# A recommendation tower: two lines of ids spread by TensorE, and one last block of 64 samples with one-tile large layers

## The chip, the cores and the metric

One core of one Trainium2 chip runs the whole kernel. The metric is the device time of one execution in microseconds (us); the value before is the median of three runs. Engine names follow the profile: PE is TensorE's matmul side, PEld its weight loads, DVE VectorE, ACT ScalarE, POOL GpSimd, SP the queue of SyncE.

## The reference

512 samples have 26 categorical features each. Every feature looks up a row of 128 numbers in its own table; a 27th row is the dense input. All pairs of the 27 rows of a sample are multiplied (351 dot products), and these with the dense row go through three layers:

```python
e = jnp.stack([tbl_0[ids[:, 0]], ..., tbl_25[ids[:, 25]]], axis=1)
combined = jnp.concatenate([e, r_dense_x[:, None, :]], axis=1)
interact = jnp.einsum('bfd,bgd->bfg', combined, combined)
z = interact[:, _TRIU_I, _TRIU_J]
h = jnp.concatenate([z, r_dense_x], axis=1)
h = jnp.maximum(h @ W_top1 + b_top1, 0.0)      # 479 -> 512
h = jnp.maximum(h @ W_top2 + b_top2, 0.0)      # 512 -> 256
y = h @ W_top3                                 # 256 -> 1
```

## The kernel before

**Two ways to look up.** Sixteen features are gathered: 64 indirect DMAs of 128 rows each, issued one after the other by GpSimd (line 306), each for 8 samples. Their row numbers come from `ids_raw`, the first DMA of SP, through two DVE instructions (L318, L321). Ten features are looked up as one-hot products: the ids of a feature, copied to all 128 partitions by a broadcast DMA (`hot_raw`, 256 KB each, L265 and for the first one L379), are shifted on ACT (L390); DVE compares them per chunk of 128 table rows into a 0/1 mask (L331); PE multiplies the mask with the chunk, once with a rounded high part of the table (cut by ACT at L401, multiplied at L479) and once with the low rest (made by DVE at L340, multiplied at L485). That is 86 chunks in 43 pieces of two, each piece four matmuls of 512 columns. A ring of 14 masks lies between DVE and PE. The first two tables come in halves by DMAs of their own.

**Interactions.** The gathered rows are transposed on PE (L495, a step is four gathers, the last three steps have 2, 1 and 1) and copied by ACT to `emb` (L414), which holds 32 rows for each sample, of which 27 are used and the padding is set to zero by DVE at the start (L315). Steps 0 to 7 are multiplied two samples at a time (L512), steps 8 to 17 one by one (L518). DVE merges each step's result (L346, L348).

**Layers.** The samples are worked on in blocks of 128, 128, 128, 64, 32 and 32. For each block DVE and ACT spread the merged products to `z` (two quadrants each, eight copies of line 235 on each engine), PE does layer 1 (L537, 512 outputs, 4 x 4 products), DVE and ACT apply the first rectifier to half of the partitions each (L356, L422), PE does layer 2 (L555), ACT the second rectifier (L433), PE layer 3 (L563), and ACT copies the result to `y` (L441): once for samples 0 to 255, once for 256 to 479, once for the last 32. `TILES1` and `TILES2` say into how many column tiles a product of 128 output rows is cut: 2 means two matmuls of 64 rows each with weights of 64 columns, for the same 128 outputs. All these matmuls are fp32, which the trace shows as two records each.

**The order.** All engines run lists that a planner in the file makes when the kernel is built (`jobs`, `plan`). It gives each job an engine, a duration, what it needs and an earliest time, and then takes again and again the job that can start first, among equals the one with the longest remaining chain behind it. `FIRST_BY` moves a job by hand in that comparison; it is empty before. Where PE would stand idle for long the planner puts blank matmuls (`fill`, L571). Before the first piece PE runs 14 blank matmuls (L575). A layer 2 of a block other than the first and the last waits for the rectifier of layer 2 of the block before it (L548) and for the finished copies to `y` (L550).

Of the kernel before, what the change touches and what calls it, by code (L numbers as in the profile page):

```python
# [12 lines left out]
P = 128  # L13
# [26 lines left out]
PAIRED = range(0, 8)  # L40
# [6 lines left out]
BLOCK_AT = [0, 128, 256, 384, B - 2 * PAD, B - PAD, B]  # L47
BLOCKS = len(BLOCK_AT) - 1
BN = 128
Y_AT = [0, 256, B - PAD, B]  # L50
TILES1 = [2] * BLOCKS
TILES2 = [2] * (BLOCKS - 1) + [4]
# [5 lines left out]
WARM = 14  # L58
# [4 lines left out]
MASK_RING = 14  # L63
# [40 lines left out]
def y_of(n):  # L104
    return next(i for i in range(len(Y_AT) - 1) if BLOCK_AT[n] < Y_AT[i + 1])

def last_block_of_y(i):
    return max(n for n in range(BLOCKS) if y_of(n) == i)
# [6 lines left out]
def tower(nc, table, gather_ids, hot_tables, hot_ids, x_t, x_rows, second, w1, w2, b2, w3, out):  # L116
    with ExitStack() as ctx:
# [16 lines left out]

        hot_raw = sb("hot_raw", [P, TABLE_RING, B], I32)
# [10 lines left out]
        merged_pairs = sb("merged_pairs", [P, len(PAIRED_GROUPS), PAIR, MERGED], F32)  # L146
# [13 lines left out]
        p_1 = pb("p_1", [P, L_RING, 512], F32)  # L160
# [10 lines left out]
        iota_done = sem("iota_done")  # L171
        zeroed = sem("zeroed")
# [65 lines left out]
        def l1_columns(n, c, end):  # L238

            return p_1[:, n % L_RING, c * BN:end * BN].rearrange("p (c n) -> p c n", n=BN)[:, :, 0:block_samples(n)]  # L240

        def l2_columns(n, m):

            bank = p_2 if n < BLOCKS - 1 else p_t[:, STEPS % T_RING]
            return bank[:, m * BN:m * BN + block_samples(n)]

        def l3_columns(i, first, end):

            bank = p_2 if i < len(Y_AT) - 2 else p_t[:, STEPS % T_RING]
            return bank[0:1, 256 + first - Y_AT[i]:256 + end - Y_AT[i]]  # L250
# [8 lines left out]
        def _(sp):  # L259
            sp.dma_start(ids_raw[:], gather_ids).then_inc(ids_in, 16)  # L260
            sp.dma_start(tab[:, 0, half(0, 0)], hot_tables[0][:, half(0, 0)]).then_inc(tab_in[0], 16)
            for e in range(1, NH):
                if e >= TABLE_RING:
                    sp.wait_ge(hot_ids_ready, e - TABLE_RING + 1)
                sp.dma_start(hot_raw[:, e % TABLE_RING, :], hot_ids[:, e, :]).then_inc(hot_ids_in[e], 16)  # L265
# [23 lines left out]
            sp.wait_ge(y_ready, len(Y_AT) - 1)  # L289
# [4 lines left out]
        def _(pool):  # L294
            for i, n in enumerate(SIZES):
# [4 lines left out]
                                    base=0, pattern=[[-1, P]], channel_multiplier=1).then_inc(identity_ready, 1)  # L300
            pool.wait_ge(ids_ready, 1)
# [9 lines left out]
        def _(dve):  # L311
            nc.vector.memset(blank[:], 0.0).then_inc(blank_ready, 1)
            dve.wait_ge(iota_done, len(SIZES))
            nc.vector.tensor_copy(chunk_row[:], chunk_row_i[:]).then_inc(chunk_row_ready, 1)
            nc.vector.memset(emb[:, :, SLOTS:PAD], 0.0).then_inc(pad_ready, 1)  # L315

            dve.wait_ge(ids_in, 16)
# [3 lines left out]
            nc.vector.tensor_scalar(row_ids[:], ids_clamped[:], ids_raw[:, NGATHER + 1:NGATHER + 2], None, ALU.add).then_inc(ids_ready, 1)  # L321

# [55 lines left out]
        def _(act):  # L378
            act.dma_start(hot_raw[:, 0, :], hot_ids[:, 0, :]).then_inc(hot_ids_in[0], 16)  # L379
# [3 lines left out]
            def shift_ids(e):  # L383

                if e == 0:
                    act.wait_ge(chunk_row_ready, 1)
                act.wait_ge(hot_ids_in[e], 16)
                if e >= TABLE_RING:
                    act.wait_ge(mask_ready, FIRST_CHUNK[e - TABLE_RING + 1])
                nc.scalar.activation(hot_shifted[:, e % TABLE_RING, :], hot_raw[:, e % TABLE_RING, :], ACT.Identity,  # L390
                                     bias=chunk_row[:, SIZES.index(HC[e]), 0:1], scale=-1.0).then_inc(hot_ids_ready, 1)
# [25 lines left out]
            def layer1_out(n):  # L417
# [4 lines left out]
                nc.scalar.activation(h1[64:128, n % L_RING, :, 0:block_samples(n)], l1_columns(n, 0, C1)[64:128],  # L422
# [45 lines left out]
        def _(pe):  # L468
# [54 lines left out]
            def layer1(n):  # L523
# [17 lines left out]
            def layer2(n):  # L541
# [60 lines left out]
LAYER1_TIME = {(128, 2): 3.68, (96, 2): 2.9, (64, 2): 2.1, (32, 2): 2.07, (32, 4): 1.1, (64, 4): 2.1}  # L602
LAYER2_TIME = {(128, 2): 1.95, (96, 2): 1.5, (64, 2): 1.15, (32, 2): 1.13, (32, 4): 0.76}
# [8 lines left out]
def jobs():  # L612
# [8 lines left out]
    for e in range(NH):  # L621
        job(act, 0.72, [("residue", e - TABLE_RING, 1)], "shift", e, at=IDS_AT + IDS_STEP * e)
        for h in range(2):
# [3 lines left out]
            job(dve, 0.52 * n, [("shift", e), ("high", e, h) if e else None, ("hot", (FIRST_CHUNK[e] + (h + 1) * n - MASK_RING - 1) // HOT_PIECE)], "residue", e, h, at=5.3)  # L627
        job(act, 1.11 if e < NH - 1 else 0.35, [("hot", FIRST_CHUNK[e + 1] // HOT_PIECE - 1)], "hot_copy", e)
    job(act, 0.87, [("hot_copy", NH - 1)], "hot_copy_rest")
    for i in range(PIECES_HOT):  # L630
        e, c = CHUNKS[(i + 1) * HOT_PIECE - 1]
        job(pe, 0.93, [("residue", e, int(c >= HC[e] // 2)), ("hot_copy", e - 2)], "hot", i, count=8)
    job(act, 1.2, [("high", NH - 1, 1)], "x_copy", at=48.0)
    for k in range(STEPS):
        n = len(step_gathers(k))
        job(pe, 0.15 * n, [("t_copy", k - T_RING)], "transpose", k, at=landing(STEP_AT[k + 1]), count=2 * n)
        job(act, 0.17 + 0.11 * n, [("transpose", k)], "t_copy", k)
        paired = k in PAIRED
        job(pe, (0.24 if paired else 0.16) * n, [("t_copy", k), ("hot_copy_rest",) if step_samples(k)[0] >= FIRST_PART else ("hot_copy", NH - 1), ("x_copy",), ("merge", k - Z_RING)], "interact", k, count=(16 if paired else 32) * n)
        job(dve, 0.22 + (0.16 if paired else 0.105) * n, [("interact", k)], "merge", k)  # L640
    for n in range(BLOCKS):
# [13 lines left out]
    for i in range(len(Y_AT) - 1):  # L655
        job(act, 0.15 + 0.0008 * (Y_AT[i + 1] - Y_AT[i]), [("layer3", last_block_of_y(i))], "y_out", i)
# [8 lines left out]
def plan():  # L665
# [16 lines left out]
    free = {"PE": 5.5, "DVE": 4.8, "ACT": 4.4}  # L682
    end = {}
    order = {"PE": [], "DVE": [], "ACT": []}
    inter, fetched = 0, FETCH_AHEAD
# [92 lines left out]
```

## Time and profile before

| | |
|---|---|
| median of 3 runs | 108.69 us (108.42 to 108.81) |
| the profiled execution | 108.28 us |
| its span, first to last instruction | 106.4 us |
| PE busy | 97.3 us, 91% of the span |
| DVE, ACT, POOL busy | 72.6, 63.1, 66.3 us |
| granted TensorE clock | 1.00 of full speed over the whole span |

Busy time is time with at least one instruction of the engine under way. The matmuls of PE are pipelined: a record is longer than the distance to the next one, so a rate is read from the starts of neighbouring groups. Start times count from the span's start.

### The profile page before, as it was taken

Reading aid. Unit: us, or ns where it says so; the run is one execution under the profiler, and the core shown is the slowest. Engines: PE = TensorE matmul, PEld = TensorE weight load, DVE = VectorE, ACT = ScalarE, POOL = GpSimd, SP = SyncE. Lnnn points to the kernel's source line nnn. Section 1 sums busy time; section 2 is a strip of 40 time slices with the busy share of each in tenths; the row PEclk is TensorE's granted clock in tenths of the full one; section 3 lists DMA queues with packets and bytes.
Section 4 is the critical chain, followed back from the end, with each engine's and each line's share of the span. In section 5 each row is a group of like instructions: output and inputs, shape, how many; then the busy total and the mean of one; then the engine's idle time right before and its main releaser. Section 6 shows DMA issues by size and latency. Waiting matters only on the chain.

```text
span 106.4 us, 3893 instructions
## 1 busy us (share of the span) xinstructions
PE 97.3 (91%) x1652; PEld 79.1 (74%) x1653; DVE 72.6 (68%) x201; ACT 63.1 (59%) x131; POOL 66.3 (62%) x72
## 2 busy tenths in 40 slices
PE   5969889999999999999799999999997998978991
PEld 2326568888888767888599979897886986957880
DVE  4679999999999999995048999402291157197210
ACT  3369796877968955427321969504278149649523
POOL 3177787787777777877777777777777775000000
PEclk9999999999999999999999999999999999999999
DMA  2899958779788858458752122221211122000000
GB/s 41 259 362 387 314 109 337 201 210 330 197 255 315 213 197 240 94 138 253 233 175 55 49 55 57 65 63 49 55 49 55 49 59 68 12 0 6 6 0 7
DMA packets 6907, 14.96 MB, mean 141 GB/s; under 512 B 1973, under 2 KB 2101, under 8 KB 6875
## 3 DMA queue, kind: packets, MB, share of 16 engines
q1 hardware_dynamic: 4554, 9.99, 27.5%
q0 software_dynamic: 2048, 4.20, 16.0%
q10 hardware_dynamic: 288, 0.52, 1.6%
q8 instruction: 13, 0.21, 0.8%
q14 instruction: 4, 0.03, 0.1%
HBM read 14.70 MB, written 0.00 MB: 138 GB/s over the span
## 4 chain that ended last, share of the span: by engine, by line
PE 36%; POOL 33%; DMA 15%; issue 12%; ACT 1%; DVE 0%; ACTq 0%
POOL gathered L306 33%; DMA gathered<-in_table,row_ids 12%; PE p L537 9%; PE p L555 7%; PE p_z L512 7%; PE p_t L495 5%; PE p_z L518 4%; DMA ids_raw<-in_gather_ids 3%; PE p L563 2%; ACT h L433 1%; PE p_t L555 1%; PE p_z L571 1%; PE p_t L563 0%; DVE ids_clamped L318 0%; DVE row_ids L321 0%
## 5 line engine op out<-in xcount | busy, mean ns | idle before, releaser
L306 POOL DMA_INDIRECT gathered<-in_table,row_ids x64 | 65.4, 1022 | 22.5 <-issue 18.0
L331 DVE TENSOR_SCALAR mask<-hot_shifted 128x512 fp32r<-128x512 f32 x86 | 32.1, 435 | 1.0 <-ACT hot_shifted L390 1.0
L479 PE MATMUL p<-mask,high 128*128 128x512 f32 x86 | 27.5, 400 | 1.0 <-ACT high L401 1.0
L485 PE MATMUL p<-mask,low 128*128 128x512 f32 x86 | 27.3, 397 | 0.5 <-DVE low L340 0.4
L485 PEld LDWEIGHTS p<-mask,low 128*128 128x128 f32 x86 | 15.9, 188 | 5.2 <-DVE low L340 2.1
L479 PEld LDWEIGHTS p<-mask,high 128*128 128x128 f32 x86 | 15.6, 188 | 5.0 <-ACT high L401 1.9
L537 PE MATMUL p<-z,w_sb 128*64 128x128 f32 (+2 forms) x384 | 17.5, 249 | 1.5 <-issue 1.0
L537 PEld LDWEIGHTS p<-z,w_sb 128*64 128x64 f32 x384 | 16.4, 137 | 2.7 <-DVE z L235 1.6
L401 ACT CAST high<-tab 128x512 fp32r<-128x512 f32 (+1 forms) x20 | 12.2, 651 | 5.1 <-DMA tab<-in_hot_table 5.1
L406 ACT COPY emb<-p 128x512 f32<-128x512 f32 (+1 forms) x10 | 10.6, 1063 | 7.1 <-PE p L485 7.1
L340 DVE TENSOR_TENSOR low<-tab,high 128x512 fp32r<-128x512 f32 (+1 forms) x20 | 14.4, 719 | 0.2 <-ACT high L401 0.2
L356 DVE TENSOR_SCALAR h<-p 64x512 f32<-64x512 f32 (+2 forms) x6 | 3.0, 506 | 14.6 <-PE p L537 14.6
L414 ACT COPY emb<-p_t 128x512 f32<-128x512 f32 (+2 forms) x18 | 9.4, 536 | 4.1 <-PE p_t L495 3.7
L495 PE MATMUL p_t<-identity,gathered 128*128 128x128 f32 x64 | 10.1, 280 | 1.4 <-DMA gathered<-in_table,row_ids 1.3
L235 ACT COPY z<-merged 27x32 f32<-27x32 f32 (+3 forms) x32 | 9.2, 289 | 2.4 <-DVE merged L348 2.0
L495 PEld LDWEIGHTS p_t<-identity,gathered 128*128 128x128 f32 x64 | 7.2, 140 | 4.1 <-DMA gathered<-in_table,row_ids 1.8
L235 ACT COPY z<-merged_pairs 27x128 f32<-27x128 f32 (+1 forms) x16 | 6.3, 394 | 5.0 <-DVE merged_pairs L348 4.2
L390 ACT ACTIVATE hot_shifted<-hot_raw,chunk_row 128x512 f32<-128x512 int32 x10 | 7.2, 721 | 2.5 <-DMA hot_raw<-in_hot_ids 2.5
L422 ACT ACTIVATE h<-p 64x512 f32<-64x512 f32 (+2 forms) x6 | 2.7, 450 | 9.6 <-PE p L537 9.6
L555 PE MATMUL p<-h,w_sb 128*64 128x128 f32 (+2 forms) x160 | 8.2, 255 | 0.0
L518 PE MATMUL p_z<-emb 128*32 128x27 f32 x512 | 7.2, 195 | 0.9 <-issue 0.9
L512 PE MATMUL p_z<-emb 128*64 128x54 f32 x256 | 7.9, 223 | 0.0
(39 smaller groups left out, 69.1 us busy)
## 6 DMA issues: line engine op xcount, KB each, us to landing
tab<-in_hot_table SPq DMA_DIRECT2D x5, 512.0 KB, 4.0
hot_raw<-in_hot_ids SPq DMA_DIRECT2D x9, 256.0 KB, 5.2
tab<-in_hot_table SPq DMA_DIRECT2D x3, 640.0 KB, 4.3
w_sb<-in_w SPq DMA_DIRECT2D x6, 256.0 KB
gathered<-in_table,row_ids POOLq DMA_INDIRECT x64, 3.6
tab<-in_hot_table SPq DMA_DIRECT2D x3, 256.0 KB, 6.3
hot_raw<-in_hot_ids ACTq DMA_DIRECT2D x1, 256.0 KB, 4.1
tab<-in_hot_table ACTq DMA_DIRECT2D x1, 256.0 KB, 5.2
```

The lines of the kernel that those rows point to most:

```text
L235: last = copy(dst[:, :, :, s], source[:, :, j * CQ:j * CQ + columns(j)])
L306: nc.gpsimd.indirect_dma_start(gathered[:, g % G_RING, :], None, table, bass.IndirectOffsetOnAxis(row_ids[:, g:g + 1], 0)).then_inc(gather ...
L331: nc.vector.tensor_scalar(mask[:, m % MASK_RING, :], hot_shifted[:, e % TABLE_RING, :], float(-c), None, ALU.is_equal).then_inc(mask_ready, 1)
L340: nc.vector.tensor_tensor(low[:, slot, half(e, h)], tab[:, slot, half(e, h)], high[:, slot, half(e, h)], ALU.subtract).then_inc(low_ready, 1)
L401: nc.scalar.copy(high[:, e % TABLE_RING, half(e, h)], tab[:, e % TABLE_RING, half(e, h)]).then_inc(high_ready, 1)
L479: nc.tensor.matmul(p_1[:, e % 2, :], high[:, e % TABLE_RING, c * D:(c + 1) * D], mask[:, m % MASK_RING, :], start=(c == 0), stop=False)
L485: nc.tensor.matmul(p_1[:, e % 2, :], low[:, e % TABLE_RING, c * D:(c + 1) * D], mask[:, m % MASK_RING, :], start=False, stop=(c == HC[e] - ...
L495: last = nc.tensor.transpose(p_t[:, k % T_RING, i * P:(i + 1) * P], gathered[:, g % G_RING, :], identity[:])
L512: last = nc.tensor.matmul(p_z[64 * half:64 * half + 64, k % Z_RING, i * w:(i + 1) * w], emb[:, first:first + PAIR, :], emb[:, first:first ...
L518: last = nc.tensor.matmul(p_z[PAD * s:PAD * s + PAD, k % Z_RING, i * SLOTS:(i + 1) * SLOTS], emb[:, g * GROUP + s, :], emb[:, g * GROUP + ...
L537: last = nc.tensor.matmul(l1_columns(n, c, c + 1)[i:i + rows, 0], w1_sb[:, t, c * P + i:c * P + i + rows], z[:, t, BLOCK_AT[n]:BLOCK_AT[n ...
L555: last = nc.tensor.matmul(l2_columns(n, m)[i:i + rows], w2_sb[:, c, m * P + i:m * P + i + rows], h1[:, n % L_RING, c, 0:block_samples(n)], ...
```

## The change

Six things, all in one diff:

1. The ids of the first two one-hot features are no longer broadcast by DMA. One DMA on ACT's queue brings both lines (4 KB) to partition 0. DVE copies each line to a rounded form, and PE multiplies it with a column of ones, which puts the ids in all 128 partitions of a PSUM bank. ACT's shift reads them there.
2. The padding of `emb` is zeroed in two parts: samples 0 to 287 on DVE, the rest on GpSimd ahead of the gathers.
3. The blank matmuls at the start are 7, then the first spread, 2, the second spread, and 4.
4. The last two blocks of 32 samples become one of 64. Layers 1 and 2 of the three blocks of 128 use one tile of 128 columns; the two blocks of 64 keep two tiles.
5. `y` is copied once for each block, and layer 2 of a middle block waits for the copy of the block before it (and by it for that block's layer 3).
6. The planner: other start times and durations, a count of instructions in pages of 256 instead of a fetch rate, and seven entries in `FIRST_BY`. The ring of masks is 13 instead of 14.

```diff
-BLOCK_AT = [0, 128, 256, 384, B - 2 * PAD, B - PAD, B]
+BLOCK_AT = [0,128,256,384,448,512]
-Y_AT = [0, 256, B - PAD, B]
-TILES1 = [2] * BLOCKS
-TILES2 = [2] * (BLOCKS - 1) + [4]
+TILES1 = [1,1,1,2,2]
+TILES2 = [1,1,1,2,2]
-WARM = 14
+WARM, WARM_BETWEEN, WARM_LAST = 7, 2, 4
+SPREAD_IDS = 2
+PAD_SPLIT = 288
-MASK_RING = 14
+MASK_RING = 13
...
+def banks(n):
+    return 1 if C1 * block_samples(n) <= 512 else 2
+def blocks_read(n):
+    return n if n > 0 and max(banks(n), banks(n - 1)) > 1 else n - 1
...
+        def line_r(e):
+            return mask[0:1, MASK_RING - 1 - e, :]
@@ SP
-                sp.dma_start(hot_raw[:, e % TABLE_RING, :], hot_ids[:, e, :]).then_inc(hot_ids_in[e], 16)
+                if e >= SPREAD_IDS:
+                    sp.dma_start(hot_raw[:, e % TABLE_RING, :], hot_ids[:, e, :]).then_inc(hot_ids_in[e], 16)
...
-            sp.wait_ge(y_ready, len(Y_AT) - 1)
+            sp.wait_ge(y_ready, BLOCKS)
@@ GpSimd, ahead of the wait for ids_ready
+            nc.gpsimd.memset(emb[:, PAD_SPLIT:B, SLOTS:PAD], 0.0).then_inc(pad_half_ready, 1)
@@ DVE
             nc.vector.memset(blank[:], 0.0).then_inc(blank_ready, 1)
+            nc.vector.memset(ones[:], 1.0).then_inc(ones_set, 1)
             dve.wait_ge(iota_done, len(SIZES))
             nc.vector.tensor_copy(chunk_row[:], chunk_row_i[:]).then_inc(chunk_row_ready, 1)
-            nc.vector.memset(emb[:, :, SLOTS:PAD], 0.0).then_inc(pad_ready, 1)
-
+            dve.wait_ge(ones_set, 1)
+            nc.vector.tensor_copy(ones_r[:], ones[:]).then_inc(ones_ready, 1)
+            nc.vector.memset(emb[:, 0:PAD_SPLIT, SLOTS:PAD], 0.0).then_inc(pad_ready, 1)
+
+            dve.wait_ge(ids_line_in, 16)
+            nc.vector.tensor_copy(line_r(0), hot_raw[0:1, 0, :]).then_inc(ids_line_ready, 1)
             dve.wait_ge(ids_in, 16)
...
+            for e in range(1, SPREAD_IDS):
+                nc.vector.tensor_copy(line_r(e), hot_raw[0:1, e, :]).then_inc(ids_line_ready, 1)
@@ ACT
-            act.dma_start(hot_raw[:, 0, :], hot_ids[:, 0, :]).then_inc(hot_ids_in[0], 16)
+            act.dma_start(hot_raw[0:1, 0:SPREAD_IDS, :], hot_ids[0:1, 0:SPREAD_IDS, :]).then_inc(ids_line_in, 16)
...
-                act.wait_ge(hot_ids_in[e], 16)
+                if e < SPREAD_IDS:
+                    act.wait_ge(ids_spread, e + 1)
+                    ids = p_z[:, e, :]
+                else:
+                    act.wait_ge(hot_ids_in[e], 16)
+                    ids = hot_raw[:, e % TABLE_RING, :]
...
-            def y_out(i):
-                act.wait_ge(l3_done, last_block_of_y(i) + 1)
-                first, end = Y_AT[i:i + 2]
-                nc.scalar.copy(y[:, first:end], l3_columns(i, first, end)).then_inc(y_ready, 1)
+            def y_out(n):
+                act.wait_ge(l3_done, n + 1)
+                nc.scalar.copy(y[:, BLOCK_AT[n]:BLOCK_AT[n + 1]], l3_columns(n)).then_inc(y_ready, 1)
@@ PE
                 elif n >= 1:
-                    pe.wait_ge(h2_ready, n)
-                    if y_of(n) > 0:
-                        pe.wait_ge(y_ready, y_of(n))
+                    pe.wait_ge(y_ready, n)
...
+            def spread_ids(e):
+                pe.wait_ge(ids_line_ready, e + 1)
+                nc.tensor.matmul(p_z[:, e, :], ones_r[:], line_r(e), start=True, stop=True).then_inc(ids_spread, 1)
             pe.wait_ge(blank_ready, 1)
-            for i in range(WARM):
-                nc.tensor.matmul(p_2[:], blank[:, 0:P], blank[:], start=True, stop=True)
+            warm(WARM)
+            pe.wait_ge(ones_ready, 1)
+            spread_ids(0)
+            warm(WARM_BETWEEN)
+            spread_ids(1)
+            warm(WARM_LAST)
@@ planner
-FETCH_RATE, FETCH_AHEAD = 72.0, 350
-FIRST_BY = {}
+PAGE, PAGE_TIME, PAGE_AT, WARM_COUNT = 256, 3.1, 214, 50
+FIRST_BY = {('layer3', 1): -12, ('y_out', 2): 6, ('spread_act', 3, 2): 9, ('interact', 13): -5, ('interact', 10): 6, ('spread_act', 3, 3): 3, ('interact', 4): 9}
...
-        job(pe, LAYER2_TIME[size, TILES2[n]], [("layer1_low", n), ("layer1_high", n), ("layer3", n - 1) if n < BLOCKS - 1 else ("t_copy", STEPS - T_RING), ("y_out", y_of(n) - 1) if n < BLOCKS - 1 else None], "layer2", n, count=32 * TILES2[n])
+        job(pe, LAYER2_TIME[size, TILES2[n]], [("layer1_low", n), ("layer1_high", n), ("y_out", n - 1) if n < BLOCKS - 1 else ("t_copy", STEPS - T_RING)], "layer2", n, count=32 * TILES2[n] + 2)
```

## Rows read from the trace of the kernel before

**Rows 1.** Stretches: us, busy of PE, PEld, DVE, ACT, POOL (records), clock, DMA.
```profile
10.00:48.00 38.00, 37.05 (x172) 29.52 (x171) 38.00 (x95) 27.14 (x39) 29.80 (x27) 1.00 0.73 226
52.70:96.70 44.00, 41.69 (x1202) 36.95 (x1203) 23.52 (x78) 23.55 (x62) 28.03 (x30) 1.00 0.22 59
```

**Rows 2.** Instructions in order of time, first 9 us: start, length, engine, line.
```profile
1.82 2.19 DVE L315 MEMSET emb<- 128x2560 f32 x1 [0.47 <-issue]
...
4.92 0.72 ACT L390 ACTIVATE hot_shifted<-hot_raw,chunk_row 128x512 f32<-128x512 int32 x1 [1.77 <-DMA hot_raw<-in_hot_ids]
4.96 1.10 POOL L306 DMA_INDIRECT gathered<-in_table,row_ids  x1 [3.31 <-DVE row_ids L321]
...
5.68 0.94 DVE L331 TENSOR_SCALAR mask<-hot_shifted 128x512 fp32r<-128x512 f32 x2 [1.00 <-ACT hot_shifted L390]
6.21 1.14 ACT L401 CAST high<-tab 128x512 fp32r<-128x512 f32 x2 [0.56 <-DMA tab<-in_hot_table]
...
6.88 0.73 PE L479 MATMUL p<-mask,high 128*128 128x512 f32 x2 [0.98 <-ACT high L401]
```

**Rows 3.** The chain that ended last, its second piece: start, us, what.
```profile
0.74 3.37 DMA ids_raw<-in_gather_ids
```

**Rows 4.** DMA queue of instructions, and issues with KB each and us to landing.
```profile
q8 instruction: 13, 0.21, 0.8%
...
gathered<-in_table,row_ids POOLq DMA_INDIRECT x64, 3.6
...
x_sb<-in_x_t SPq DMA_DIRECT2D x1, 256.0 KB, 2.7
```

**Rows 5.** PE in order of time from 45 us on.
```profile
45.07 0.62 PE L479 MATMUL p<-mask,high 128*128 128x512 f32 x2
45.53 0.62 PE L485 MATMUL p<-mask,low 128*128 128x512 f32 x2
...
52.73 0.66 PE L495 MATMUL p_t<-identity,gathered 128*128 128x128 f32 x4 [0.67 <-DMA gathered<-in_table,row_ids]
...
59.99 0.66 PE L495 MATMUL p_t<-identity,gathered 128*128 128x128 f32 x4
60.58 1.14 PE L512 MATMUL p_z<-emb 128*64 128x54 f32 x32
...
64.19 3.71 PE L537 MATMUL p<-z,w_sb 128*64 128x128 f32 x64
...
80.97 3.71 PE L537 MATMUL p<-z,w_sb 128*64 128x128 f32 x64 [0.52 <-issue]
...
90.27 2.08 PE L537 MATMUL p<-z,w_sb 128*64 128x64 f32 x64 [0.43 <-DVE z L235]
...
95.28 1.15 PE L555 MATMUL p<-h,w_sb 128*64 128x64 f32 x32
96.36 0.33 PE L518 MATMUL p_z<-emb 128*32 128x27 f32 x16
...
99.39 0.39 PE L563 MATMUL p<-h,w_sb 128*1 128x64 f32 x4
```

**Rows 6.** Who waited for whom: us in total, times, longest.
```profile
PE p_z L518 <- issue: 0.9, 2, 0.7
```

**Rows 7.** POOL, ACT and DVE in order of time, from 87 us on.
```profile
87.78 2.40 ACT L235 COPY z<-merged 27x64 f32<-27x64 f32 x8 [1.04 <-DVE merged L348]
...
88.63 0.94 POOL L306 DMA_INDIRECT gathered<-in_table,row_ids  x1 [0.30 <-issue]
...
92.47 0.42 DVE L356 TENSOR_SCALAR h<-p 64x256 f32<-64x256 f32 x1 [2.64 <-PE p L537]
...
97.06 0.52 ACT L433 ACTIVATE h<-p,b_sb 128x64 f32<-128x64 f32 x2
...
97.20 1.58 DVE L235 COPY z<-merged 27x32 f32<-27x32 f32 x8
...
104.65 0.17 ACT L441 COPY y<-p_t 1x32 f32<-1x32 f32 x1 [0.16 <-PE p_t L563]
```

More of the change, by code:

```diff
@@ L39 @@
 PAIR = 2
-PAIRED = range(0, 8)
+PAIRED = range(0,8)
 HALF = SLOTS // 2
@@ L236, in copy_to_z, with l1_columns, l1_all, h1_all @@
             last.then_inc(signal, 1)
-        def l1_columns(n, c, end):
-            return p_1[:, n % L_RING, c * BN:end * BN].rearrange("p (c n) -> p c n", n=BN)[:, :, 0:block_samples(n)]
-        def l2_columns(n, m):
[L244 to L250, printed above, removed]
+        def l1_columns(n, c):
+            size = block_samples(n)
+            if banks(n) == 1:
+                return p_1[:, n % 2, c * size:(c + 1) * size]
+            return p_1[:, c // 2, c % 2 * size:(c % 2 + 1) * size]
+        def l1_all(n, rows):
+            size = block_samples(n)
+            if banks(n) == 1:
+                return p_1[rows, n % 2, 0:C1 * size].rearrange("p (c n) -> p c n", c=C1)
+            return p_1[rows, :, 0:2 * size].rearrange("p b (c n) -> p b c n", c=2)
+        def h1_all(n, rows):
+            out = h1[rows, n % L_RING, :, 0:block_samples(n)]
+            return out if banks(n) == 1 else out.rearrange("p (b c) n -> p b c n", b=2)
+        def p_2_of(n):
+            return p_2 if n < BLOCKS - 1 else p_t[:, STEPS % T_RING]
+        def l2_columns(n, m):
+            return p_2_of(n)[:, m * block_samples(n):(m + 1) * block_samples(n)]
+        def l3_columns(n):
+            return p_2_of(n)[0:1, 0:block_samples(n)]
+        def line_r(e):
+            return mask[0:1, MASK_RING - 1 - e, :]
         def half(e, h):
@@ L571, in fill, with warm @@
                     nc.tensor.matmul(p_z[:, k % Z_RING, :], blank[:, 0:P], blank[:], start=True, stop=True)
-            pe.wait_ge(blank_ready, 1)
-            for i in range(WARM):
-                nc.tensor.matmul(p_2[:], blank[:, 0:P], blank[:], start=True, stop=True)
+            def warm(n):
+                for i in range(n):
+                    nc.tensor.matmul(p_2[:], blank[:, 0:P], blank[:], start=True, stop=True)
+            def spread_ids(e):
+                pe.wait_ge(ids_line_ready, e + 1)
+                nc.tensor.matmul(p_z[:, e, :], ones_r[:], line_r(e), start=True, stop=True).then_inc(ids_spread, 1)
+            pe.wait_ge(blank_ready, 1)
+            warm(WARM)
[4 more added lines that the diff above has]
+            warm(WARM_LAST)
             for what, *i in PE_ORDER:
@@ L626, in jobs @@
                 "high", e, h, at=TABLE_AT + TABLE_STEP * e)
-            job(dve, 0.52 * n, [("shift", e), ("high", e, h) if e else None, ("hot", (FIRST_CHUNK[e] + (h + 1) * n - MASK_RING - 1) // HOT_PIECE)], "residue", e, h, at=5.3)
+            job(dve, 0.52 * n, [("shift", e), ("high", e, h) if e else None, ("hot", (FIRST_CHUNK[e] + (h + 1) * n - MASK_RING - 1) // HOT_PIECE)], "residue", e, h, at=4.7)
         job(act, 1.11 if e < NH - 1 else 0.35, [("hot", FIRST_CHUNK[e + 1] // HOT_PIECE - 1)], "hot_copy", e)
@@ L680, in remaining @@
         return rank[key]
-    free = {"PE": 5.5, "DVE": 4.8, "ACT": 4.4}
+    free = {"PE": 5.0, "DVE": 4.4, "ACT": 3.9}
     end = {}
     order = {"PE": [], "DVE": [], "ACT": []}
-    inter, fetched = 0, FETCH_AHEAD
+    inter, issued, page_ready = 0, WARM_COUNT, 0.0
     while len(end) < len(todo):
@@ L701, in plan @@
             order["PE"].append((free["PE"], ("fill", inter, int((gap - FILL_SPARE) / FILL_TIME))))
+            issued += 2 * int((gap - FILL_SPARE) / FILL_TIME)
         if engine == "PE":
-            fetched = min(FETCH_AHEAD, fetched + FETCH_RATE * gap)
-            time = max(time, (count - fetched) / FETCH_RATE)
-            fetched = min(FETCH_AHEAD, fetched + FETCH_RATE * time - count)
+            now, left, each = start, count, time / count
+            while left:
+                step = min(left, PAGE - (issued - PAGE_AT) % PAGE)
+                now, left, issued = now + step * each, left - step, issued + step
+                if (issued - PAGE_AT) % PAGE == 0:
+                    now = max(now, page_ready)
+                    page_ready = now + PAGE_TIME
+            time = now - start
         end[key] = free[engine] = start + time
```

56 lines of the change are left out of this document (30 added, 26 removed).

## The prediction

> **What bounds the kernel now.** Three readings, in this order. First the stretches. From 10 to 48 us DVE is busy for the whole 38.00 us and PE for 37.05 [rows 1]: the one-hot phase is limited by masks and low parts on DVE, with PE just behind. From 52.7 to 96.7 us PE is busy 41.69 of 44.00 us and every other engine under 29 [rows 1]: here PE is the limit. So time is won by starting both phases earlier, by taking work off PE, or out of the 2.3 us in which it idles.
>
> Second the start, in order of time. Nothing useful runs before the ids: the shift of the first ids starts at 4.92, the first mask at 5.68, the first high part at 6.21 (it waited for its table's DMA), the first one-hot matmul at 6.88, the first gather at 4.96 [rows 2]. The gathers depend on `ids_raw`, which takes 3.37 us to land [rows 3]; DVE is anyway in the padding's memset until 1.82 + 2.19 = 4.01 [rows 2].
>
> Third PE in order of time. After the last one-hot piece it waits 0.67 us for gathered rows and goes on at 52.73; it stands 0.52 us ahead of layer 1 of block 2 at 80.97, which ACT's copies to `z` release, and 0.43 ahead of layer 1 of block 3 [rows 5]. Inside runs of single interactions, where nothing is waited for, it stands 0.9 us in two stops [rows 6]. Layer 2 of block 3 (95.28) runs between the last two interactions; the last one starts at 96.36 and ends at 96.69 [rows 5]. The last copy to `y` ends at 104.82 [rows 7], 8.13 us after that.
>
> **The change part by part.** I add up against the profiled execution (108.28 us, span 106.4). The median of the runs is 0.41 us above it, and I carry the difference over to the median.
>
> *Start of the gathers.* 256 KB of broadcast on ACT's queue, in flight beside `ids_raw`, become 4 KB; so do 256 KB on SP's queue right behind the first table. Lower end for the landing: `x_sb`, 256 KB in a quieter time, 2.7 us; upper end the 3.37 of now [rows 4, 3]. DVE must also be free: 288 of 512 samples of the padding take 1.23 of the 2.19 us [rows 2], so about 3.1 us, then the copy of the first line. No row shows a copy on one partition; DVE's copy of a 27x32 tile takes 0.20 (1.58 for eight) [rows 7], a mask of 512 columns 0.47 (0.94 for two) [rows 2], so 0.2 to 0.6, I take the mask's 0.5, as its column count is the same. That is over at 3.6, earlier than the 4.1 of now. I take 0.4 us earlier for the gathers, bounds 0 and 0.7. The memset on GpSimd is hidden by the wait of 3.31 us ahead of the first gather [rows 2]; without that cover it would cost what DVE needed for these samples, about 1 us.
>
> *Start of the one-hot phase.* The shift now follows line, copy (3.6), and one matmul, behind seven blank ones which end near 4.2; so it starts near 4.5 instead of 4.92, the mask 0.4 earlier. The first table lands behind 256 KB less and beside 256 KB less; 256 KB at 226 GB/s [rows 1] is 1.1 us, of which I count half, as the DMA engines have a share of only 0.73 there; so the first high part starts near 5.7 instead of 6.21. The phase is DVE's, and DVE starts 0.4 to 0.5 earlier: it ends 0.4 earlier, bounds 0 and 1.0. Step 7's transposes, on which PE waited at 52.73, also come 0.4 earlier, by the gathers. A ring of 13 masks costs nothing: DVE shows no wait for the ring, and it is busy without a gap [rows 1]. **Term: -0.4.**
>
> *One tile.* Layer 1 of 128 samples is 64 records in 3.71 us [rows 5]: a pair of half-width records each 0.116. With one tile the pair becomes one full-width record with 128 weight columns. Lower end: the same 0.116, no change. Upper end: the fp32 transposes with weights of 128 columns, four in 60.58 - 59.99 = 0.59, so 0.148 each [rows 5]. The one-hot matmuls show that a full-width weight load can hide behind another matmul: their distance is (45.53 - 45.07)/2 = 0.23 [rows 5] for 512 columns, of which 512 cycles at full clock are 0.213. That is nearer to the lower end, and I take 0.13. Layer 1 has 32 such records and layer 2 has 16: 48 x 0.014 = 0.67 us for each block, 2.0 for three; lower end 0, upper end 48 x 0.032 x 3 = 4.6. Some of it (layer 2 of blocks 1 and 2) falls where PE now idles or runs blanks. **Term: +1.5.**
>
> The Trainium skill ("TensorE: Matmul & The Clock Gate", Packing small matmuls) says that a weight load overlaps matmuls in flight only where the row group differs. By that rule each full-width load would stand bare, and the change would lose more than it gains; the 0.23 us above speak against it.
>
> *One last block and the new wait.* Layer 2 of block 3 now needs `y_out(2)`, thus layer 3 of block 2, and `FIRST_BY` puts `y_out(2)` back behind other ACT work. The last interactions need only their copies, so they go ahead: layer 2 of block 3 (96.36 - 95.28 = 1.08) and layer 3 of a block (0.39) [rows 5] leave the stretch ahead of the last interaction and fill PE's wait for the last copies to `z` (2.40 us for 64 samples [rows 7]). **Term: -1.5**, bounds 0 and -1.5. The same wait costs middle blocks a copy to `y` with its handovers, 0.3 each if PE has nothing else; it mostly has. **Term: +0.2**, bounds 0 and +1.0.
>
> *The order.* PE idles 2.3 us in 52.7 to 96.7 [rows 1]; less the 0.9 of fetching that is 1.4, and about 0.6 of blanks stand ahead of layer 1 of block 2. The list now counts pages and has seven hand-set entries, among them interaction 13 earlier (it releases block 3). I take 0.8 of these 2.0; bounds +0.5 and -2.0, as a list moves losses too. **Term: -0.8.**
>
> *The tail.* After the last interaction now 8.13 us. After the change everything of the 64 samples is behind it: merge 0.51 (97.20 - 96.69), ACT's eight copies 2.40, handover 0.09, layer 1 2.08, handover 0.12, rectifier 0.42, 0.05, layer 2 1.15, 0.1, rectifier 0.52, 0.05, layer 3 0.39, 0.05, copy to `y` 0.20 [rows 5, 7]: 8.13. Two blocks of 32 cost PE twice as much (layer 1 is as long for 32 samples as for 64), but they overlap with the copies; one block saves the work and loses the overlap. **Term: 0.**
>
> Sum: -0.4 + 1.5 - 0.5 - 1.5 + 0.2 - 0.8 = -1.5. 108.69 - 1.5 = **107.2 us**.
>
> **Rivals.** *One tile is dear* (chance 0.12): full-width fp32 records follow at the transposes' 0.148, since a load stands before each. Then that term is 4.6 x 0.75 = 3.5 instead of 1.5, and the time 109.2: slower. It decides from a distance of 0.144 on (three blocks, 144 records, 0.75 of it on the path, 1.5 us to lose). For it: the transposes have weights of 128 fp32 columns like these. Against: each transpose also changes its weights after 128 columns, yet the one-hot loads hide.
>
> *No gain* (0.20): the first ids pass one DMA, a DVE copy, PE and ACT instead of a DMA and ACT. If the line lands only 0.4 us later than assumed, the shift is not earlier, and with it neither masks nor one-hot phase; and the list only moves its idle time elsewhere: -1.5 + 0.4 + 0.8 = -0.3, 108.4. Against it: 512 KB less in a stretch in which table and ids are both waited for.
>
> *The gathers alone set the end* (0.12): PE work and list are so much better that the last interaction waits for nothing but the last gather, issued at 88.63 - 0.4. Landing by 3.6 [rows 4, 7], transposes, copy and interaction 1.0: 92.8 instead of 96.69, with a landing of 4.1 rather 93.3. That is -3.4, 105.3. Against it: PE's work alone, 52.3 + 41.7 - 1.5 + 2.0, ends at 94.5.
>
> **How the numbers follow.** My forecast has 0.56. Faster or slower by 0.5%, 0.54 us, is what a measurement can tell from no change. The forecast's own range is 106.3 to 108.1 and counts as faster but for 0.03; the gather case is faster. The no-gain case splits: 0.06 faster, 0.11 same, 0.03 slower. The dear tile is slower but for 0.02. Together faster 0.71, same 0.16, slower 0.13. The range reaches 105.5, which takes most of the gather case in, and 108.8, which takes in most of the no-gain case and leaves the dear tile out.
>
> **What would show it.** First one-hot matmul at 6.2 to 6.5, first gather near 4.6, step 7's transposes near 52.3. Layer 1 of 128 samples in 4.2 us with 32 records; 4.7 means the dear tile. q8 with 11 packets. Layer 2 of block 3 behind the last interaction, that one ending near 95.2; and 8.1 us from there to the last copy. If the last interaction is no earlier than 96.2, the order failed; if the distance behind it is over 8.6, the tail did.

## The result and the profile after

The changed kernel takes 104.2 us (median; 103.76 to 104.78), the kernel before 108.62 in the same runs: ratio 0.960, 95% interval 0.955 to 0.965. That is 4.4 us less, where 1.5 were forecast, and below the range (105.5 to 108.8). The profiled execution has a span of 102.0 us against 106.4. Single executions can take over 1.5% longer than the fastest of the same kernel; the times and ratios of the experiments leave these out, and only the profile of e4 is of such a one (109.53 us).

PE from the last steps on, in order of time (lines of the changed kernel: L542 transposes, L566 single interactions, L585 layer 1, L601 layer 2, L609 layer 3):

```profile
52.19 0.66 PE L542 MATMUL p_t<-identity,gathered 128*128 128x128 f32 x4 [0.47 <-DMA gathered<-in_table,row_ids]
...
62.62 3.81 PE L585 MATMUL p<-z,w_sb 128*128 128x128 f32 x32
66.26 0.60 PE L542 MATMUL p_t<-identity,gathered 128*128 128x128 f32 x4
...
71.70 1.95 PE L601 MATMUL p<-h,w_sb 128*128 128x128 f32 x16
73.58 1.83 PE L566 MATMUL p_z<-emb 128*32 128x27 f32 x126
...
79.69 3.81 PE L585 MATMUL p<-z,w_sb 128*128 128x128 f32 x32 [1.17 <-DVE z L248]
...
90.48 0.44 PE L542 MATMUL p_t<-identity,gathered 128*128 128x128 f32 x2
91.25 0.73 PE L566 MATMUL p_z<-emb 128*32 128x27 f32 x32 [0.34 <-ACT emb L462]
92.59 2.09 PE L585 MATMUL p<-z,w_sb 128*64 128x64 f32 x64 [0.60 <-ACT z L248]
95.14 2.08 PE L585 MATMUL p<-z,w_sb 128*64 128x64 f32 x64 [0.46 <-issue]
97.02 1.13 PE L601 MATMUL p<-h,w_sb 128*64 128x64 f32 x32
```

Against [rows 5] the reader should see three things. The last interaction ends at 91.25 + 0.73 = 91.98 instead of 96.69. Behind it come two layers 1 and block 3's layer 2: before, layer 1 of block 3 ran at 90.27 and its layer 2 at 95.28, both ahead of the last interaction. And layer 1 of 128 samples with one tile takes 66.26 - 62.62 = 3.64 us from its start to the start of what follows, layer 2 takes 73.58 - 71.70 = 1.88. With two tiles it was the same, 84.61 - 80.97 = 3.64 and 88.96 - 87.06 = 1.90. From the kernel before:

```profile
84.61 0.66 PE L495 MATMUL p_t<-identity,gathered 128*128 128x128 f32 x4
...
87.06 1.97 PE L555 MATMUL p<-h,w_sb 128*64 128x128 f32 x32
88.96 0.88 PE L495 MATMUL p_t<-identity,gathered 128*128 128x128 f32 x6
```

ACT in the same stretch:

```profile
90.84 0.43 ACT L462 COPY emb<-p_t 128x128 f32<-128x128 f32 x2
91.30 3.73 ACT L248 COPY z<-merged 27x64 f32<-27x64 f32 x12
95.06 0.38 ACT L470 ACTIVATE h<-p 64x256 f32<-64x256 f32 x1
```

These twelve copies are the second quadrant of block 3 and both of block 4. The first quadrant of block 3 was copied before, at 89.55, behind the copies to `emb` of all but the last two gathers. While ACT works on block 4, PE does layer 1 of block 3: that is what fills the wait for one big last block.

The stretch from step 7's transposes to the end of the last interaction (columns as in [rows 1]):

```profile
52.19:91.98 39.79, 37.87 (x960) 34.35 (x960) 21.30 (x68) 21.40 (x54) 27.81 (x30) 1.00 0.25 65
```

The same stretch before was 43.96 us long (52.73 to 96.69) with 41.69 busy [rows 1]. So 4.17 us went: 3.82 of PE's busy time, which is layer 1 (2.07) and layer 2 (1.08) of block 3, moved behind, and about 0.6 of blanks that are no longer planned; the other 0.35 are idle time. The stretch starts 0.54 earlier. Behind it, to the end of the last copy to `y` at 100.38, it is 8.40 us instead of 8.13. 4.17 + 0.54 - 0.27 = 4.44, the whole difference of 104.82 and 100.38.

The start:

```profile
1.99 1.26 DVE L354 MEMSET emb<- 128x1440 f32 x1 [0.26 <-issue]
3.17 0.35 DVE L357 CAST mask<-hot_raw 1x512 fp32r<-1x512 int32 x1
3.45 0.23 DVE L359 TENSOR_SCALAR ids_clamped<-ids_raw 128x64 int32<-128x64 int32 x1
...
4.25 1.10 POOL L342 DMA_INDIRECT gathered<-in_table,row_ids  x1 [1.30 <-DVE row_ids L362]
4.85 0.69 ACT L438 ACTIVATE hot_shifted<-p_z,chunk_row 128x512 f32<-128x512 f32 x1 [1.68 <-PE p_z L627]
5.57 0.76 DVE L374 TENSOR_SCALAR mask<-hot_shifted 128x512 fp32r<-128x512 f32 x2 [1.28 <-ACT hot_shifted L438]
6.33 0.81 PE L526 MATMUL p<-mask,high 128*128 128x512 f32 x2
```

The first gather starts 0.71 us earlier, the first one-hot matmul 0.55, the shift and the masks only 0.1 [rows 2]: the spread of the ids is no faster than the broadcast was. From the parts on DMA:

```profile
q8 instruction: 11, 0.18, 0.7%
...
ids_raw<-in_gather_ids SPq DMA_DIRECT2D x1, 33.0 KB, 1.8
```

`ids_raw` lands in 1.8 us instead of 3.37 [rows 3], below my lower bound of 2.7, and then waits for DVE. q8 has 11 packets, as forecast.

Only a part of this start comes back in the traces of the experiments. In the eight with exactly this start the first gather begins between 4.25 and 4.29 and `ids_raw` lands in 1.7 to 1.9 us; in the four with the start of before it begins between 4.96 and 5.45, and the landing takes 3.4 to 3.9. That is the gain. The shift, though, begins between 4.72 and 5.18 against 4.91 to 5.81, and the first one-hot matmul between 6.19 and 8.02 against 6.88 to 7.60: the 0.55 us belong to this one execution.

### The profile page after: what moved, and what is told of

Same layout as the page of the kernel before. It is cut to its first block, busy times and chain, and to the rows that moved or that the text cites. A ratio compares the mean times of both kernels' runs of the same rounds, so it can differ in the third digit from the quotient of the medians.

```text
span 102.0 us, 3316 instructions
## 1 busy us (share of the span) xinstructions
PE 93.8 (92%) x1375; PEld 76.6 (75%) x1375; DVE 70.7 (69%) x196; ACT 60.8 (60%) x122; POOL 67.5 (66%) x73
## 4 chain that ended last, share of the span: by engine, by line
POOL 55%; issue 18%; DMA 10%; PE 10%; DVE 3%; ACT 2%; ACTq 0%
POOL gathered L342 55%; DMA gathered<-in_table,row_ids 10%; PE p L585 4%; PE p_t L542 2%; DVE emb L354 1%; ACT z L248 1%; PE p_z L566 1%; PE p_t L601 1%; PE p L601 1%; ACT h L481 1%; ACT emb L462 0%; PE p L609 0%; PE p_t L609 0%; DVE mask L357 0%; DVE blank L348 0%
## 5 line engine op out<-in xcount | busy, mean ns | idle before, releaser
L585 PE MATMUL p<-z,w_sb 128*64 128x64 f32 (+1 forms) x224 | 15.6, 246 | 2.2 <-DVE z L248 1.2
L585 PEld LDWEIGHTS p<-z,w_sb 128*64 128x64 f32 (+1 forms) x224 | 14.9, 161 | 2.7 <-DVE z L248 1.3
L542 PE MATMUL p_t<-identity,gathered 128*128 128x128 f32 x64 | 10.3, 280 | 1.7 <-DMA gathered<-in_table,row_ids 1.5
L542 PEld LDWEIGHTS p_t<-identity,gathered 128*128 128x128 f32 x64 | 7.2, 140 | 4.5 <-DMA gathered<-in_table,row_ids 3.0
L399 DVE TENSOR_SCALAR h<-p 64x512 f32<-64x512 f32 (+1 forms) x5 | 2.9, 575 | 10.4 <-PE p L585 10.4
L248 ACT COPY z<-merged 27x64 f32<-27x64 f32 (+2 forms) x24 | 7.7, 322 | 0.5
L560 PEld LDWEIGHTS p_z<-emb 128*64 128x64 f32 x256 | 7.6, 138 | 0.3 <-issue 0.3
L389 DVE COPY merged<-p_z 128x112 f32<-128x112 f32 (+2 forms) x10 | 2.5, 249 | 7.3 <-PE p_z L566 7.3
L566 PE MATMUL p_z<-emb 128*32 128x27 f32 x512 | 7.0, 195 | 0.5 <-ACT emb L462 0.3
L470 ACT ACTIVATE h<-p 64x512 f32<-64x512 f32 (+1 forms) x5 | 2.5, 507 | 8.1 <-PE p L585 8.0
L566 PEld LDWEIGHTS p_z<-emb 128*32 128x32 f32 x512 | 5.9, 110 | 1.8 <-issue 1.1
```

The lines of the kernel that those rows point to most:

```text
L542: last = nc.tensor.transpose(p_t[:, k % T_RING, i * P:(i + 1) * P], gathered[:, g % G_RING, :], identity[:])
L560: last = nc.tensor.matmul(p_z[64 * half:64 * half + 64, k % Z_RING, i * w:(i + 1) * w], emb[:, first:first + PAIR, :], emb[:, first:first ...
L566: last = nc.tensor.matmul(p_z[PAD * s:PAD * s + PAD, k % Z_RING, i * SLOTS:(i + 1) * SLOTS], emb[:, g * GROUP + s, :], emb[:, g * GROUP + ...
L585: last = nc.tensor.matmul(l1_columns(n, c)[i:i + rows], w1_sb[:, t, c * P + i:c * P + i + rows], z[:, t, BLOCK_AT[n]:BLOCK_AT[n + 1]], sta ...
```

## Experiments

The lists of the planner are kept fixed where a part is undone, so that only this part differs; e3 and e7 alone are planned anew; "block 3 late" below means that its layer 1 runs behind the last interaction.

**e1: two tiles again.**

```diff
 PE_ORDER, DVE_ORDER, ACT_ORDER = (...)
+TILES1 = TILES2 = [2] * BLOCKS
```

> The changed kernel with two column tiles in layers 1 and 2 of every block, all three lists kept as they are (the planner runs before the tiles are set). In the changed kernel layer 1 of 128 samples takes 3.66 us with one tile against 3.71 with two before. If one tile only matters by PE time, this run is within 0.3 us of the changed kernel (104.2): 104.2 to 104.5. If one tile pays by its 288 fewer instructions and the fetches, it is 0.5 to 1.5 us slower, with 12 or 13 packets on q8 and stops without a wait inside runs of single interactions. If one tile is dear, as my slower rival had it, this run is faster than 103.7.

Measured: 104.38 us, ratio 0.962 (0.957 to 0.967), the changed kernel 0.960 (0.955 to 0.965). q8 has 12 packets. One tile is neither dear nor the source of the gain; alone, a few tenths of a microsecond for it can't be told from nothing here.

**e2: the start of before** (broadcasts, padding on DVE, 14 blanks) in the changed kernel.

```diff
-SPREAD_IDS = 2
-PAD_SPLIT = 288
+SPREAD_IDS = 0
+PAD_SPLIT = 512
...
-            spread_ids(0)
```

> The changed kernel with the start of before: both lines of ids broadcast by DMA, the whole padding on DVE, 14 blank matmuls; lists as in the changed kernel. The first gather started 0.71 us earlier in the changed kernel, the first one-hot matmul 0.55. If the gathers set the end (the chain that ended last lies 55% on POOL), all 0.7 come back: 104.9. If PE sets it, 0.5: 104.7. If the start only mattered to an idle PE, nothing: 104.2.

Measured: 104.28 us, ratio 0.961 (0.955 to 0.967). In its profile the first gather starts at 5.45, 1.2 us behind the changed kernel, and the last copy to `y` ends 0.5 later. The time between is not rigid: the last gather is only 0.8 later (88.68).

**e3: no hand entries in the planner.**

```diff
-FIRST_BY = {('layer3', 1): -12, ('y_out', 2): 6, ('spread_act', 3, 2): 9, ...}
+FIRST_BY = {}
```

> The changed kernel with an empty FIRST_BY, planned anew. My theory is that the order at the end (layers 1 and 2 of block 3 behind the last interactions) is worth some 3 us; the planner without entries still puts layer 1 of block 3 ahead of the last two interactions. I expect 106 to 108. If the entries are only finishing touches, 104.2 to 105.

Measured: 107.87 us, ratio 0.995 (0.990 to 0.999). Start, tiles and block of 64 are all there, and nearly nothing of the gain. PE in order of time:

```profile
90.64 0.44 PE L542 MATMUL p_t<-identity,gathered 128*128 128x128 f32 x2
91.00 0.60 PE L609 MATMUL p<-h,w_sb 128*1 128x128 f32 x4
92.63 2.08 PE L585 MATMUL p<-z,w_sb 128*64 128x64 f32 x64 [1.03 <-issue]
94.64 0.46 PE L566 MATMUL p_z<-emb 128*32 128x27 f32 x32
```

The last rows are transposed at the same time as in the changed kernel (90.48), but a layer 1 and the wait for its copies stand between them and their interaction, which starts at 94.64 instead of 91.25. The whole plan was made anew here, so more than the place of block 3 differs; e4 isolates that.

**e4: block 3 moved forward by hand,** all else as in the changed kernel.

```diff
+move(PE_ORDER, ("layer1", 3), ("interact", 14))
+for s in HIGH_QUADRANTS:
+    move(ACT_ORDER, ("spread_act", 3, s), ("t_copy", 14))
+move(ACT_ORDER, ("layer1_high", 3), ("t_copy", 16))
+move(DVE_ORDER, ("layer1_low", 3), ("merge", 14))
```

> The changed kernel with block 3 alone moved forward: its copies to z on ACT ahead of the copies of transposes 14 and 15, its layer 1 ahead of interaction 14. Layer 1 (2.07 us) and the wait for its copies then stand ahead of the last interactions, and PE has nothing for the 2.4 us in which the last block is copied to z. Theory (order): 2.0 to 3.0 us slower, 106.2 to 107.2. Rival (the gathers set the end, PE has room): under 1 us slower.

Measured: 108.37 us, ratio 1.000 (0.996 to 1.005). More than expected. ACT and PE in order of time, then two stretches (us, PE busy, granted clock, DMA):

```profile
89.33 2.39 ACT L248 COPY z<-merged 27x64 f32<-27x64 f32 x8 [0.86 <-DVE merged L391]
91.74 0.86 ACT L462 COPY emb<-p_t 128x512 f32<-128x512 f32 x2
```
```profile
91.82 2.09 PE L585 MATMUL p<-z,w_sb 128*64 128x64 f32 x64 [1.20 <-DVE z L248]
...
95.60 0.66 PE L566 MATMUL p_z<-emb 128*32 128x27 f32 x32 [0.34 <-DVE merged L391]
99.37 3.64 PE L585 MATMUL p<-z,w_sb 128*64 128x64 f32 x64 [3.11 <-ACT z L248]
102.73 1.21 PE L601 MATMUL p<-h,w_sb 128*64 128x64 f32 x32
```
```profile
96.30:99.30 3.00, 0.00 (x0) 1.00 0.00 0
99.30:102.00 2.70, 2.63 (x51) 0.53 0.02 6
```

The interaction starts 4.35 us later than in the changed kernel (91.25). Layer 1 itself is 2.1 of that. PE also stands 1.20 us ahead of it, as it waits for copies to `z`; and ACT's eight copies for block 3 now stand ahead of its copies to `emb` (91.74, in the changed kernel 88.62), so that the interactions could not have run in that gap. PE then has nothing for 3.11 us. When it starts again the clock is granted at 0.53, which is the level of 1.2 GHz, and layer 1 takes 3.64 instead of 2.08 us.

**e8: e4 with 12 blank matmuls in the gap.**

```diff
+PE_ORDER.insert(PE_ORDER.index(("layer1", 4)), ("fill", 18, 12))
```

> The run with block 3 moved forward (e4) stood 3.1 us with PE idle ahead of the last layer 1; then the granted clock was 0.53 and that layer 1 took 3.64 us instead of 2.08. Here 12 blank matmuls (2.6 us) stand in that gap, nothing else is changed. If the gap took the clock, layer 1 is back at 2.1 and layer 2 near 0.93, the span is 1.5 to 2.0 us below e4's 107.7, and what is left against the changed kernel (102.0), some 4 us, is order alone. If the slow layer 1 came from something else, nothing changes.

```profile
95.79 2.54 PE L617 MATMUL p_z<-blank 128*128 128x512 bf16 x11 [0.16 <-issue]
98.75 2.09 PE L585 MATMUL p<-z,w_sb 128*64 128x64 f32 x64 [0.42 <-issue]
100.63 0.98 PE L601 MATMUL p<-h,w_sb 128*64 128x64 f32 x26
102.04 0.39 PE L601 MATMUL p<-h,w_sb 128*64 128x64 f32 x6 [0.42 <-issue]
```
```profile
98.70:100.60 1.90, 1.85 (x63) 1.00 0.03 9
```

Layer 1 is back at 2.09 us with the clock at 1.00: the gap had taken the clock. All executions agree: the mean clock over the span is 0.984 or less in nine of ten of e4 and in two of ten of e8. From its start to that of layer 2 it is 1.88 us instead of 3.36. The times of e8, 108.11 us, ratio 0.997 (0.993 to 1.002), do not separate it from e4. By the ratios (0.997 and 0.960) some 4 us against the changed kernel are left: order alone.

**e6: block 3 late in the kernel before,** nothing else of the change.

```diff
+move(PE_ORDER, ("layer1", 3), ("interact", 17))      # here: behind
+move(PE_ORDER, ("layer2", 3), ("layer1", 4))
+for s in HIGH_QUADRANTS[::-1]:
+    move(ACT_ORDER, ("spread_act", 3, s), ("t_copy", 17))
...
```

> The kernel before with its order at the end alone changed by hand: layer 1 of block 3 behind the last interaction, its layer 2 behind layer 1 of block 4, its copies on ACT behind the last transposes' copies. No other part of the change. If the late block 3 is what gains, the last interaction ends 3 us earlier (near 93.5) and the time falls by 1.5 to 2.5: 106 to 107. If it gains only together with one block of 64, as with blocks of 32 PE's work behind the interactions (four layers) is the limit, within 0.5 of 108.6 or above.

Measured: 108.81 us, ratio 1.004 (0.999 to 1.009). This order alone gains nothing. ACT, then PE:

```profile
92.00 4.43 ACT L235 COPY z<-merged 27x64 f32<-27x64 f32 x16
96.68 0.38 ACT L422 ACTIVATE h<-p 64x256 f32<-64x256 f32 x1 [0.25 <-PE p L537]
97.08 1.99 ACT L235 COPY z<-merged 27x32 f32<-27x32 f32 x8
```
```profile
94.50 4.09 PE L537 MATMUL p<-z,w_sb 128*64 128x64 f32 x128 [2.05 <-ACT z L235]
98.39 1.16 PE L555 MATMUL p<-h,w_sb 128*64 128x64 f32 x32
```

The last interaction is early here too (it ends at 92.45 instead of 96.69), but behind it ACT has 24 copies to `z` for three blocks, 6.4 us, and PE three layers 1. PE waits 2.05 us for the first.

**e7: the changed kernel with the last block cut into 32 + 32,** planned with the same entries.

```diff
-BLOCK_AT = [0,128,256,384,448,512]
+BLOCK_AT = [0, 128, 256, 384, 448, 480, 512]
```

> The changed kernel with the last block of 64 cut into two of 32 again, planned with the same entries; layers 1, 2 of block 3 stay behind the last interactions. PE then has layers 1 of 3.9 and 2.1 us behind them instead of 4.1, and ACT 24 copies to z of 0.25 to 0.30 instead of 16. If merging the blocks pays by itself, this is 1.5 to 2.5 us slower than the changed kernel: 105.7 to 106.7. If the order is all, under 0.5 slower.

Measured: 107.8 us, ratio 0.997 (0.993 to 1.000), by the ratios 4 us above the changed kernel. Its last interaction starts at 91.22, as early as there; block 3 is late.

```profile
92.40 4.08 PE L585 MATMUL p<-z,w_sb 128*64 128x64 f32 x128 [0.84 <-ACT z L248]
96.84 2.06 PE L585 MATMUL p<-z,w_sb 128*64 128x32 f32 x64 [0.36 <-issue]
98.69 1.16 PE L601 MATMUL p<-h,w_sb 128*64 128x64 f32 x32
100.52 0.38 PE L609 MATMUL p<-h,w_sb 128*1 128x64 f32 x4 [0.67 <-ACT h L481]
101.29 1.12 PE L601 MATMUL p<-h,w_sb 128*64 128x32 f32 x32 [0.38 <-ACT y L488]
```

A layer 1 for 32 samples costs as much as for 64 (2.06 us for 64 records, 4.08 for the 128 of two layers), and layers 2 and 3 now go in turn through the new wait for the copy to `y` (0.38) and the rectifier (0.67).

**e5: the new start alone in the kernel before.**

```diff
+            warm(WARM)
+            pe.wait_ge(ones_ready, 1)
+            spread_ids(0)
+            warm(WARM_BETWEEN)
+            spread_ids(1)
+            warm(WARM_LAST)
...
```

> The kernel before with the changed start alone (ids lines spread by TensorE, padding in two parts, 7, 2 and 4 blank matmuls, 13 masks), its lists as before. First gather near 4.25, first one-hot matmul near 6.3 as in the changed kernel. Undoing the start cost the changed kernel only 0.1 to 0.5 us, though everything began 1.2 us later. If the start passes through whole: 0.55 us less, 108.1. If the layers' order eats it: within 0.2 of 108.6.

Measured: 107.74 us, ratio 0.993 (0.989 to 0.997): 0.7 us, a little more than the first gather's gain passes through. Together with e2 (0.1, with overlapping intervals) the start is worth 0.1 to 0.7.

**e11: start and tiles undone together,** so that of the change only the block of 64, the lists and the copies to `y` are left.

```diff
 # e2, and in addition
+TILES1 = TILES2 = [2] * BLOCKS
```

> The changed kernel with the start of before and two tiles in every layer 1 and 2, lists as in the changed kernel: of the change only the last block of 64, the lists and the copies to y for each block are left. One block alone (e4, e8) and the late block 3 alone (e6) gave nothing. If the two together are the gain: 0.8 to 1.0 us above the changed kernel, ratio to before 0.965 to 0.972. If the gain needs the start or the one tile too, the ratio is above 0.98.

Measured: 104.92 us, ratio 0.969 (0.965 to 0.973). Over three quarters of the gain, 3.4 of 4.4 us, are left. They come from the block of 64 and the late block 3 together: the lists differ from those of before in more than block 3, but with these lists and block 3 alone forward (e4) the ratio is 1.000, and with the same entries and the last block cut (e7) 0.997.

Start and tiles don't add up either. Undone singly they cost 0.1 (e2) and 0.2 us (e1), together 1.0 (0.969 against 0.960). Two tiles beside the start of before thus cost some 0.9 us (e2 to e11), though the intervals of these two overlap.

**e10 and e9: the padding out of the start,** beside the changed kernel once more.

```diff
-            nc.vector.memset(emb[:, 0:PAD_SPLIT, SLOTS:PAD], 0.0).then_inc(pad_ready, 1)
...
+                    if (e, h) == (NH - 1, 1):
+                        nc.vector.memset(emb[:, 0:PAD_SPLIT, SLOTS:PAD], 0.0).then_inc(pad_ready, 1)
```

> The changed kernel with DVE's part of the padding (1.26 us) moved from the start to behind the last low part, where DVE stood idle 5.2 us, and the ids of the gathers ahead of the copy of the first line; lists as in the changed kernel. The ids of the gathers landed 1.8 us after their issue, near 2.6, and waited for DVE till 3.45, so the first gather moves from 4.25 to about 3.4. If the gathers set the end of the changed kernel (rival), the last one lands 0.8 earlier and the time falls by 0.6 to 0.8: 103.5. If ACT's copies to z and PE's order set it, as I hold since the undone start cost so little: 0.1 to 0.4 less, 103.9 to 104.1.

> The changed kernel itself once more, to stand beside the padding run on the same chip: 104.2, ratio to before 0.96.

Measured on the same chip: e10 103.19 us, ratio 0.953 (0.950 to 0.956); e9 103.6 us, ratio 0.958 (0.955 to 0.961). e10's first gather starts at 3.51 and its last at 86.98 (e9: 4.27, 87.95), but in the profile its last interaction (91.38) and its end are where they were. The profiled execution of e10 took 103.76 us, over half a microsecond more than its median, so the times weigh more here: e10 is the fastest version by 0.4 us, and the intervals overlap. So the end does not follow the gathers one for one. That they have no part in it is not shown: in the changed kernel the chain that ended last runs over the gathers until 88.63.

```profile
85.40 3.23 DMA gathered<-in_table,row_ids
```

## Why the prediction was wrong

**Where it failed: the term "one last block and the new wait" and the term "one tile".** I moved layer 2 of block 3 and a layer 3 behind the last interaction (-1.5). What moved are layer 1 and layer 2 of block 3, 3.15 us; the layer 3 of block 2 stayed ahead (89.04). I read `y_out(2)` among the seven entries and passed over `('spread_act', 3, 2): 9` and `('spread_act', 3, 3): 3`, which hold back ACT's copies of block 3 and with them its layer 1. Without all seven entries (e3) the ratio is 0.995, with block 3 alone moved forward (e4) 1.000. The planner in the file shows what single entries do to the lists, if not to the time. With either of the two taken out, it puts layer 1 of block 3 ahead of interaction 17. With `('y_out', 2)` taken out, the order of all layers and interactions on PE stays as it is. With the two alone, it plans the end as with none, so the other entries are needed too. No such list was timed.

Deeper than the missed 2 us lies that I summed terms that depend on each other. Late block 3 gives nothing (e6), the big block gives nothing (e4, e8; e3 with the planner's own order 0.5%), both give 3.4 us (e11). e4 and e6 are one hand-made order each, so a better order for either alone is not excluded. A last block of 64 leaves PE with nothing for the 2.4 us of copies; a late block 3 needs work of ACT and PE behind the last interaction, for which two blocks of 32 leave no room. Each fills the hole of the other. My tail of 8.13 us counted the hole for the big block and didn't ask what stood in it.

**One tile: +1.5 forecast, no cost measured.** The distance of full-width records is 3.64 / 32 = 0.114 us. A pair of half-width records before was the same 3.64 / 32: my 0.116 took the length of the group (3.71) for the distance. The transposes' 0.148 was no neighbour. Undoing it moves the ratio by 0.002 (e1), and it was not dear beside the start of before either (e11). So "no change" was right, my place between the bounds was wrong, and this term alone is 1.5 of the 2.9 us by which the sum was short. In the changed kernel a full-width weight load of layer 1 lasts 192 ns on average and the matmuls are 114 ns apart, so the loads overlap them.

```profile
L585 PEld LDWEIGHTS p<-z,w_sb 128*128 128x128 f32 x96 | 10.9, 192 | 1.4 <-DVE z L248 1.3
```

The Trainium skill ("TensorE: Matmul & The Clock Gate", Packing small matmuls) has the rule on row groups, by which each full-width load would stand bare; this does not show here. The same section of the Trainium skill names the background weight buffer as the other case in which a load is pulled ahead of matmuls in flight, and that agrees with the 192 and 114 ns; that it is this buffer no run here shows.

**The start: -0.4 forecast.** 0.71 earlier for the gathers, 0.54 for step 7, between 0.1 and 0.7 us in time (e2, e5), so the term holds. Its two halves do not: the gathers were under-sized, because `ids_raw` lands in 1.8 us, and the masks over-sized: the shift is only 0.07 earlier.

**Fewer instructions: -0.5.** 11 packets, as forecast; but e1 with 12 is no slower within its interval, so a gain by fetching is not shown.

**The wait for the copy to `y`: +0.2,** and **the order: -0.8.** Blanks (0.6) and idle time (0.35) fell by 0.9 together; I can't split this between the two terms. **The tail: 0** forecast, +0.27 measured.

**Rivals.** "The gathers alone" came nearest in time (105.3) and is right in part: the chain does run over the gathers until 88.63. But gathers 0.8 us earlier at the start (e10) gave some 0.4 us, and gathers 1.2 us later (e2) cost 0.1. "No gain" is refuted by the time; but the first of its reasons came near, as the shift is hardly earlier. "One tile is dear" is refuted by e1.

## What to carry to other kernels

When a change makes the last tile of work bigger, ask what the engines do during the copies that now come after the last input: the gain or the loss lies there, and work that was ready earlier may be worth holding back for it. Don't add up edits that use the same gap; cost them as pairs. And read every hand-set priority as an edit of its own: here the place of one block in the lists, set by such numbers, decided over the whole gain.

## What was not expected of the hardware

**A gap at the end cost twice.** In e4, 3.11 us without PE work was followed by a granted clock of 0.53 and a layer 1 of 3.64 us instead of 2.08; blanks in the gap (e8) kept it at 1.00. The Trainium skill ("TensorE: Matmul & The Clock Gate", The HAM clock gate) describes this fall from 2.4 to 1.2 GHz after idle time; e4 and e8 agree.

**The first matmuls vary in speed, and no cost of it is seen.** In e7 the blanks and the first one-hot matmuls took longer than in the changed kernel, and in e8 the same. PE at the start of e7:

```profile
4.29 0.79 PE L627 MATMUL p_z<-mask,ones_r 1*128 1x512 f32 x1
...
6.70 1.89 PE L622 MATMUL p<-blank 128*128 128x512 bf16 x4
8.02 1.41 PE L526 MATMUL p<-mask,high 128*128 128x512 f32 x2
...
51.75 0.60 PE L542 MATMUL p_t<-identity,gathered 128*128 128x128 f32 x4
```

Two one-hot matmuls take 1.41 us there and 0.81 in the changed kernel, and the first starts at 8.02 instead of 6.33; yet step 7 is transposed at 51.75, earlier than the 52.19 of the changed kernel. DVE is busy for 38.00 us of the stretch from 10 to 48 us in both, so it sets the pace; PE is busy 37.98 in e7 and 36.67 in the changed kernel. That the clock is the reason for the long matmuls is not shown: the granted clock reads 1.00 from the start in both traces.
